# Selective scan in units of 1568 columns, with the decays in an SBUF ring and C spread over four PSUM banks

**Profiler page.** How to read it: one execution, slowest core, us unless ns; L and a number is a source line. 1 busy time by engine, 2 the same in 40 slices (tenths; PEclk the granted TensorE clock), 3 DMA queues, 4 the chain that set the end, 5 groups by cost and what they waited for, 6 DMA issues and landing times.

```text
span 884.6 us, 31576 instructions; the slowest of 8 cores (881.4 to 884.6 us)
## 1 busy us (share of the span) xinstructions
PE 765.4 (87%) x13480; PEld 623.2 (70%) x13480; DVE 578.6 (65%) x1697; ACT 386.1 (44%) x1459; POOL 328.4 (37%) x594
## 2 busy tenths in 40 slices
PE   0799999999999999999999997867777778878687
PEld 0788888888888888888887886534454555654456
DVE  5455544544444444444445554679999999999992
ACT  2433333333333333333332222266766767776562
POOL 2575411111111111111111110158776876876740
PEclk9955555555555555555555555879999999999999
DMA  8100000000000000000000000087444534544300
GB/s 261 45 4 3 3 3 3 4 3 3 4 3 4 3 4 3 3 4 3 3 3 4 3 3 2 2 215 221 153 121 153 159 96 153 148 131 145 74 28 27
DMA packets 8305, 48.90 MB, mean 55 GB/s; under 512 B 2052, under 2 KB 3556, under 8 KB 5092
## 3 DMA queue, kind: packets, MB, share of 16 engines
q1 hardware_dynamic: 7268, 46.56, 17.9%
q10 hardware_dynamic: 896, 0.33, 0.1%
HBM read 45.27 MB, written 1.61 MB: 53 GB/s over the span
## 4 chain that ended last, share of the span: by engine, by line
PE 58%; DVE 22%; issue 13%; ACT 5%; DMA 1%; POOL 1%; SPq 0%; DVEq 0%; POOLq 0%; ACTq 0%
PE ps L1231 17%; PE ps L1238 15%; PE ps L1213 11%; DVE arena L817 9%; DVE arena L820 9%; PE ps L1256 5%; PE ps L1272 4%; PE ps L1250 3%; DMA arena<-wh 1%; PE ps L1319 1%; ACT ps L1049 1%; DVE ps L647 1%; DVE arena L788 1%; DVE arena L829 1%; ACT h_terms L920 1%
## 5 line engine op out<-in xcount | busy, mean ns | idle before, releaser
L1231 PE MATMUL ps<-h_parts,wh_parts 128*128 128x4 f16 x4704 | 212.2, 169 | 6.1
L1238 PE MATMUL ps<-h_parts,wh_parts 128*128 128x8 f16 x4704 | 200.0, 168 | 0.1
L444 POOL COPY h_terms<-h_full 128x12 f32<-128x12 f32 x196 | 42.1, 215 | 404.7 <-DVE h_full L689 404.7
L1231 PEld LDWEIGHTS ps<-h_parts,wh_parts 128*128 128x128 f16 x4704 | 171.0, 104 | 20.6 <-DVE h_parts L687 1.3
L1238 PEld LDWEIGHTS ps<-h_parts,wh_parts 128*128 128x128 f16 x4704 | 170.8, 104 | 0.2 <-DVE h_parts L692 0.2
L647 DVE TENSOR_TENSOR_SCAN ps<-rz_factors,ps 128x48 f32<-128x48 f32 (+1 forms) x392 | 96.0, 245 | 103.4 <-PE ps L1238 103.0
L917 ACT ACTIVATE n_factors<-ps 128x12 f32<-128x12 f32 x196 | 37.7, 192 | 256.1 <-DVE ps L647 256.1
L1390 PE MATMUL ps<-arena,ident 128*128 128x196 f32 (+1 forms) x512 | 147.7, 422 | 0.6 <-DVE arena L829 0.6
L1213 PE MATMUL ps<-arena,wx_sb 128*128 128x108 f32 (+1 forms) x378 | 131.4, 462 | 2.5 <-POOL arena L383 1.5
L687 DVE TENSOR_TENSOR_SCAN h_parts<-h_factors,h_terms 128x48 f16<-128x48 f32 x196 | 51.2, 261 | 87.9 <-ACT h_factors L925 87.9
L1049 ACT ACTIVATE ps<-arena,abias,a 128x390 f32<-128x390 f32 x128 | 86.2, 677 | 50.9 <-DVE arena L820 27.2
(11 more groups left out here) (211 smaller groups left out, 1047.7 us busy)
## 6 DMA issues: line engine op xcount, KB each, us to landing
wx_sb<-b_by_state SPq DMA_DIRECT2D x8, 1568.0 KB, 8.6
wh_parts<-b_by_state SPq DMA_DIRECT2D x8, 1568.0 KB, 7.6
arena<-b_by_image SPq DMA_DIRECT2D x16, 784.0 KB, 10.5
wx_sb<-wx SPq DMA_DIRECT2D x3, 576.0 KB, 16.3
arena<-wh SPq DMA_DIRECT2D x3, 576.0 KB, 13.7
x_sb<-x_seq SPq DMA_DIRECT2D x3, 392.0 KB, 6.4
out<-xhat SPq DMA_DIRECT2D x1, 588.0 KB, 3.4
out<-xhat SPq DMA_DIRECT2D x3, 196.0 KB, 1.9
```

Of the source, the lines that this page charges most:

```text
L1231: pe.matmul(gate_slots(t, gate)[:, m * B:(m + 1) * B, S_HIGH], wh_parts[:, 1, gate, k, m * 128:(m + 1) * 128], h_parts[:, k * B:(k + 1) * ...
L1238: mm = pe.matmul(gate_slots(t, gate)[:, m * B:(m + 1) * B, S_LOW:S_HIGH + 1], wh_parts[:, 0, gate, k, m * 128:(m + 1) * 128], h_parts[:, k ...
```

**Starting point.**

| what | value |
|---|---|
| time, median of 3 runs (lowest to highest) | 886.09 us (885.75 to 886.75) |
| the profiled execution, span of its slowest core | 884.6 us |
| spans of the 8 cores in it | 881.4 to 884.6 us |
| busy in the whole span: PE, VectorE, ScalarE, GpSimd | 87%, 65%, 44%, 37% |
| VectorE busy in slices 31 to 39 of 40 | 90% or more |
| VectorE scans, both directions, 392 columns (192) | 175.8 us, 957 ns each |
| VectorE product with C, 784 columns (96) | 93.2 us, 971 ns each |

**Reference program.**

```python
x = x + recurrent_block(group_norm(x))        # a GRU over 196 tokens of each image, 384 channels
x = x + selective_scan_block(group_norm(x))   # the part that the change touches

def selective_scan(xs, dts, As, Bs, Cs, Dsk):        # 4 directions, 192 channels, 16 states, 196 tokens
    def step(h, inp):
        u_t, d_t, B_t, C_t = inp
        dA = jnp.exp(d_t[..., None] * As)            # the decay
        h = h * dA + (d_t * u_t)[..., None] * B_t[:, :, None, :]   # the drive is the second term
        y = jnp.einsum('bkcn,bkn->bkc', h, C_t)      # product with C, then the sum over states
        return (h, y)
```

**Patch.** A unit is now two groups, 1568 columns. VectorE issues one scan and one product with C for a unit, where it issued four scans and two products. The decays are written to a ring of three units in SBUF, in a buffer that shares its columns with weights and inputs used earlier; C of both groups of a unit is spread over PSUM banks 0 to 3. The ring of drives keeps its size, 6 groups or 3 units. TensorE spreads C for a unit, then sums both groups of the unit before. ScalarE's drain of the sums moves from group 1 to group 3. GpSimd's instructions are unchanged. The diff, cut to its core:

```diff
@@ -38,7 +38,10 @@
 GC = 4 * T
 RING = 6
 HALF_C = GC // 2
-DEC = 3
+HEAD_HALVES = 3
+SG = GRP // 2
+SC = 2 * GC
+DRING = 3
 KS = (0, 2, 1, 3)
 CHUNK = 16 * T
 EPS = 1e-5
...
@@ -174,6 +173,23 @@
...
+        early_used[0] = 0
+        decay_all = carve_early(DRING * (SC + 1))
+        decay = [decay_all[:, n * (SC + 1):(n + 1) * (SC + 1)] for n in range(DRING)]
...
@@ -183,7 +199,8 @@
         used[0] = 0
         wx_cols = wx_sb[:, :, :, :].rearrange("p a b c -> p (a b c)")
         wh_cols = wh_parts[:, :, :, :, :].rearrange("p a b c d -> p (a b c d)").bitcast(F32)
-        hb = [carve(GC) for _ in range(RING)]
+        h_ring = carve(RING * GC)
+        hb = [h_ring[:, q * GC:(q + 1) * GC] for q in range(RING)]
         b_chunk = [wx_cols[:, 0:CHUNK], wh_cols[:, 0:CHUNK], carve(CHUNK)]
         delta = [carve(TC) for _ in range(2)]
         du = [carve(TC) for _ in range(2)]
...
@@ -268,14 +285,14 @@
             if g < 8:
                 return (lambda a: a[:, 0:T2].unsqueeze(1).broadcast_to([128, 2, T2]),
-                        lambda bank: ps[:, bank:bank + 2, 0:T2],
                         lambda a: a.rearrange("p (m c) -> p m c", m=2))
             return (lambda a: a[:, T2:TC].unsqueeze(1).unsqueeze(1).broadcast_to([128, 2, 2, T]),
-                    lambda bank: ps[:, bank:bank + 2, 0:T2].rearrange("p m (q t) -> p m q t", q=2),
                     lambda a: a.rearrange("p (m q t) -> p m q t", m=2, q=2))
-        def half_cols(hf):
-            return slice(hf * HALF_C, (hf + 1) * HALF_C)
+        def supergroup(u):
+            q = u % (RING // 2)
+            return h_ring[:, q * SC:(q + 1) * SC]
         block = ctx.enter_context(nc.Block())
...
@@ -773,7 +790,8 @@
             dve.wait_ge(s["z_ready"], 2 * PAIRS)
             dve.wait_ge(s["xc_ready"], 2 * PAIRS)
-            dve.memset(ps[:, 0:DEC, 0:HALF_C + 1:T], 0.0).then_inc(s["d_zero"], 1)
+            for n in range(DRING):
+                dve.memset(decay[n][:, 0:SC + 1:T], 0.0).then_inc(s["d_zero"], 1)
             dve.wait_ge(s["a_exp"], 2)
             dve.tensor_scalar(a01[:, :], a01[:, :], -1.0, None, ALU.mult).then_inc(s["a_capped"], 1)
             dve.tensor_scalar(a2[:, :], a2[:, :], -1.0, None, ALU.mult).then_inc(s["a_capped"], 1)
...
@@ -805,41 +823,35 @@
                 dve.wait_ge(s["affine_done"], i * 2 + 2)
                 dve.tensor_tensor(yc, ysq, z_out[i], ALU.mult).then_inc(s["gated"], 1)
-            def scan(st, g, hf, G):
-                q = (st * GRP + g) % RING
-                bank = (2 * (st * GRP + g) + hf) % DEC
-                if hf == 0:
-                    dve.wait_ge(s["drive_ready"], G + 1)
-                dve.wait_ge(s["decay_ready"], G * 2 + (hf + 1))
-                h = hb[q][:, half_cols(hf)]
+            def scan(st, u, U):
+                h, a = supergroup(U), decay[U % DRING]
+                dve.wait_ge(s["decay_ready"], U * 4 + 4)
+                dve.wait_ge(s["drive_ready"], U * 2 + 2)
                 if KS[st] < 2:
-                    dve.tensor_tensor_scan(h, ps[:, bank, 0:HALF_C], h, 0.0, ALU.mult, ALU.add
-                        ).then_inc(s["scan_done"], 1)
+                    dve.tensor_tensor_scan(h, a[:, 0:SC], h, 0.0, ALU.mult, ALU.add).then_inc(s["scan_done"], 1)
                 else:
-                    dve.tensor_tensor_scan(h[:, ::-1], ps[:, bank, 1:HALF_C + 1][:, ::-1], h[:, ::-1], 0.0, ALU.mult, ALU.add
+                    dve.tensor_tensor_scan(h[:, ::-1], a[:, 1:SC + 1][:, ::-1], h[:, ::-1], 0.0, ALU.mult, ALU.add
                                            ).then_inc(s["scan_done"], 1)
-            def read_out(st, g, G):
-                _, bank, view = group_aps(g)
-                h = view(hb[(st * GRP + g) % RING])
-                dve.wait_ge(s["scan_done"], G * 2 + 2)
-                dve.wait_ge(s["c_ready"], G + 1)
-                dve.tensor_tensor(h, h, bank(3), ALU.mult).then_inc(s["readout_ready"], 1)
+            def read_out(U):
+                h = supergroup(U).rearrange("p (m c) -> p m c", m=4)
+                dve.wait_ge(s["scan_done"], U + 1)
+                dve.wait_ge(s["c_ready"], U + 1)
+                dve.tensor_tensor(h, h, ps[:, 0:4, 0:T2], ALU.mult).then_inc(s["readout_ready"], 1)
             def pair(i, head, last):
                 for st in range(K4):
-                    for g in range(GRP):
-                        G = i * (K4 * GRP) + (st * GRP + g)
-                        for hf in range(2):
-                            scan(st, g, hf, G)
-                        read_out(st, g, G)
-                        if (st, g) == (2, 1) and not head:
+                    for u in range(SG):
+                        U = i * (K4 * SG) + (st * SG + u)
+                        scan(st, u, U)
+                        read_out(U)
+                        if (st, u) == (2, 0) and not head:
                             normed(i - 1)
-                        if (st, g) == (2, 5) and not head:
+                        if (st, u) == (2, 2) and not head:
                             gated(i - 1)
-                        if g == 7 and not (last and st == K4 - 1):
+                        if u == 3 and not (last and st == K4 - 1):
                             log_parts(i * K4 + st + 1)
             for i in range(PAIRS):
...
@@ -1033,16 +1045,17 @@
                 act.wait_ge(s["soft_step"], P * 3 + 2)
                 act.activation(log_rounded, lnp, ACT.Ln).then_inc(s["soft_step"], 1)
-            def decays(P, st, g, hf, H, early=False):
+            def decays(P, st, g, hf):
                 k, b = KS[st], st % 2
-                bank = (2 * (st * GRP + g) + hf) % DEC
+                U = P * SG + g // 2
                 lo = 1 if k < 2 else 0
-                r = ps[:, bank, 0:HALF_C].rearrange("p (r t) -> p r t", t=T)[:, :, 1:T]
+                at = (2 * (g % 2) + hf) * HALF_C
+                r = decay[U % DRING][:, at:at + HALF_C].rearrange("p (r t) -> p r t", t=T)[:, :, 1:T]
                 if (g, hf) == (0, 0):
                     act.wait_ge(s["delta_ready"], P + 1)
-                if not early:
-                    act.wait_ge(s["scan_done"], H - (DEC - 1))
+                if U >= DRING and (g % 2, hf) == (0, 0):
+                    act.wait_ge(s["scan_done"], U - (DRING - 1))
                 if g < 8:
                     src = delta[b][:, 0:T2].rearrange("p (r t) -> p r t", r=2)[:, :, lo:lo + T - 1]
                     c = k * N + 2 * g + hf
...
@@ -1104,10 +1117,9 @@
                     ahead = not (last and st == K4 - 1)
                     for g in range(GRP):
                         for hf in range(2):
-                            H = i * (2 * K4 * GRP) + (2 * (st * GRP + g) + hf)
-                            if not (head and 2 * (st * GRP + g) + hf < DEC):
-                                decays(i * 4 + st, st, g, hf, H)
-                        if g == 1:
+                            if not (head and 2 * (st * GRP + g) + hf < HEAD_HALVES):
+                                decays(i * 4 + st, st, g, hf)
+                        if g == 3:
                             if st == 0 and not head:
                                 drain(i - 1, True)
                             if st == 2:
...
@@ -1372,12 +1384,13 @@
                     pe.matmul(ps[:, bank, 0:T], dt_w[:, k, 2, :], xdbl[:, T:T2], start=False, stop=True
                         ).then_inc(s["dt_ready"], 1)
-            def spread(g, b):
+            def spread(u, b):
                 rhs = bcs[b][0:96, :]
-                for m in range(4):
-                    n, kind = (2 * g + m // 2, m % 2) if g < 8 else (4 * (g - 8) + m, 2)
-                    mm = pe.matmul(ps[:, 3 + m // 2, m % 2 * T:m % 2 * T + T], sel[:, n, kind, :], rhs, start=True, stop=True)
+                for g in (2 * u, 2 * u + 1):
+                    for m in range(4):
+                        n, kind = (2 * g + m // 2, m % 2) if g < 8 else (4 * (g - 8) + m, 2)
+                        mm = pe.matmul(ps[:, 2 * (g % 2) + m // 2, m % 2 * T:m % 2 * T + T], sel[:, n, kind, :], rhs, start=True, stop=True)
                 mm.then_inc(s["c_ready"], 1)
             def reduce(st, g):
...
@@ -1455,19 +1468,21 @@
                     P1, k1 = i * K4 + (st + 1), KS[(st + 1) % K4]
                     ahead = not (last and st == K4 - 1)
                     for g in range(GRP):
-                        G = i * (K4 * GRP) + (st * GRP + g)
-                        opening = head and (st, g) == (0, 0)
-                        if g == 0:
-                            pe.wait_ge(s["parts_ready"], P + 1)
-                        if not opening:
-                            pe.wait_ge(s["readout_ready"], G)
-                        spread(g, st)
-                        if not opening:
-                            if (st, g) == (0, 1) and not head:
-                                pe.wait_ge(s["y_drained"], i * 4)
-                            if (st, g) == (2, 1):
```

(51 more changed lines are left out.)

**Effect.** The edit cost 10.4% of the run time.

The changed kernel takes 978.51 us (978.0 to 978.96), against 886.42 us beside it on the same chip: a ratio of 1.1044, 95% interval 1.1031 to 1.1057. It is slower by 92 us.

A forecast was written before the change was run, and what follows sets the result against it. Scans and GpSimd's drives were to exclude each other: 200 + 158 + about 11 = 369 us, about 372 with a last product and handovers, against 278; 94 us more, put at 88, giving 974 us, 80% range 942 to 995.

The forecast's parts named there:

- The sum of what cannot overlap: Scan stage: GpSimd's 200 us, 48 scans (158) and delta preparation (about 11) run one after the other, 369 us.
- handovers: Scan stage: with a last product, they raise the serial 369 us to about 372, in place of 278.
- free start: Start of the scan stage: work that finds no conflict takes some of the 94 us back, leaving 88.
- The saved overhead: VectorE: some 0.1 us for each of four instructions saved, 0.4 us a unit, 19 us over 48 units.
- Coarser waits: Scan stage: waits, ScalarE's softplus inside a unit among them, mostly vanish, as a unit now lasts 7 us.
- The way to the other side: VectorE's scan might share the port, excluding nothing: 886 - 19 = 867 us, some lost to waits; faster 0.09.
- The chance given to "faster": Whole kernel: chance 0.09 that the change makes it faster, against same 0.02 and slower 0.89.

**Why the time rose, and why the forecast of it was close.**

The main cause: the change moved the scan's decays from PSUM to SBUF. A VectorE scan with both operands in SBUF and a GpSimd instruction that reads SBUF exclude each other for their whole length, and GpSimd computes the drives of the same scans. What had run side by side now alternates, and the scan stage grew from 278.3 to 366.0 us. Two runs isolate it. With that move alone, in the kernel before, the time went from 886.2 to 985.4 us. With everything changed but the scan taking its first operand from PSUM, there a constant column, it was 914.1 in place of 978.5 us.

**The sum of what cannot overlap.** The forecast added GpSimd's 200 us of the stage, 48 scans (158) and 11 us of delta on VectorE, 3 us more for handovers, and put 372 us against 278, less 6 us for a free start: 88 us more. The stage took 366.0 us, 87.7 more. The step held. That its size was met to 0.3 us is in part luck, as two errors cancelled. A scan alone takes 3.42 us, where the forecast worked out 3.35 and added about 3.3, so 48 take 164 us, 6 more than the 158 in the sum. The measured terms, 200 and 164 and 11, make 375 us, 9 more than the stage took, where the forecast allowed 3 in all (6 for the free start, less 3 for handovers). The timeline shows that handovers overlap a little instead of costing time: a scan ended 3.28 us after a drive, and a GpSimd instruction of 0.55 us ended 0.35 us after a scan. The idea came from two rows of the kernel before, in which a VectorE product of two SBUF tensors took 1.79 and 1.80 us in place of 0.77 and ended 0.62 us after GpSimd's drive ended. That a scan behaves as this product does was inferred then and is measured now: a scan issued 1.70 us before a drive's end finished 3.28 us after it.

The Trainium skill states this rule on its page "SBUF — State Buffer", in the section "Who interferes with whom": a VectorE instruction with two SBUF inputs contends with a GpSimd instruction that reads SBUF, not with one that only writes it. The traces agree with both halves of it. With the drives replaced by fills, the fills took 751 ns each, the scans 3.53 us on the mean in place of 4.56, and a GpSimd addition that still read took 4.04 in place of 1.43 us.

**The saved overhead.** The forecast took 0.4 us a unit, 19 us in all. With the scan on PSUM, a scan and a product follow each other every 5.17 us (782.39 to 787.56 us of its timeline), where two groups before took 5.50 (803.05 to 808.55 us): 0.33 us a unit, 16 us. The step is right and slightly too large. The rows, first with the scan on PSUM, then before:

```profile
782.39 3.42 DVE L836 TENSOR_TENSOR_SCAN arena<-ps,arena 128x1568 f32<-128x1568 f32 x1 [1.50 <-POOL arena L515]
787.56 3.42 DVE L836 TENSOR_TENSOR_SCAN arena<-ps,arena 128x1568 f32<-128x1568 f32 x1
```

```profile
803.05 1.82 DVE L817 TENSOR_TENSOR_SCAN arena<-ps,arena 128x392 f32<-128x392 f32 x2
808.55 1.83 DVE L817 TENSOR_TENSOR_SCAN arena<-ps,arena 128x392 f32<-128x392 f32 x2
```

The saving is hidden in the changed kernel, as it lies on VectorE, and VectorE no longer sets the pace alone.

**Coarser waits, said to vanish behind the exclusion.** They do: moving ScalarE's side work to the ends of units changed the kernel by 0.7 us (978.5 to 977.8). A unit, said to last 7 us, lasted 7.6 on the mean (366.0 us for 48). But in themselves they are not small. With the scan on PSUM the same move gave 34 us (914.1 to 880.4). One scan now needs all four decays of its unit. ScalarE stopped in the middle of a unit for results of TensorE, which makes them only after spreading C and summing two groups; VectorE's wait for ScalarE ahead of its scans fell from 23.6 to 0.8 us with the move.

**The way to the other side, put at 867 us.** This is the step that failed. The forecast said that without the exclusion the saved overhead alone would give 867 us, "some of it lost" to waits. With the scan on PSUM the kernel took 914 us, so more than all of it was lost, and the kernel was still slower than before. VectorE waited 35.8 us ahead of its scans, where it had waited 2.0. Its 16 instructions that prepare delta, each from two SBUF tensors, took 1.34 us each in place of 0.77, 9 us more in all; with fills in place of drives they took 0.77 again, so in the coarser order they had come to lie beside drives. Only with the side work moved as well did it reach 880 us, 0.45% faster than before. So the change had two faults of different size. The chance given to "faster" rested on a time that the run without the exclusion missed by 47 us.

**What was missing from the total.** The forecast was 974 us, 4.5 below the measurement. The part behind the last product grew from 17.7 to 21.3 us, 3.6 us, and the first scan began 1.1 us later, less than the 2 us by which cores of one execution differ there; neither stood in the sum. The part behind the last product is 20.1 us with the scan on PSUM, 19.0 with the side work moved as well, and 17.7 as before where only the decays moved to SBUF, so most of the 3.6 us belongs to the units. The last sums, over two groups, begin only after the whole unit's product.

**What stays open.** TensorE's granted clock over the stage fell from 0.98 before to 0.83 in the changed kernel. With the scan on PSUM it was 0.88 and, with the side work moved as well, 0.95:

```profile
590.00:892.00 302.00, 230.10 (x1052) 165.86 (x1053) 268.25 (x112) 172.79 (x341) 199.44 (x122) 0.88 0.44 119
590.00:860.00 270.00, 211.03 (x1061) 153.92 (x1061) 265.46 (x112) 176.53 (x346) 201.53 (x123) 0.95 0.52 134
```

TensorE was busy for 77%, 67%, 76% and 78% of the stage in these four kernels, in that order. The identity sums took 422 ns on the mean before and 498 in the changed kernel. How much of the 28 us between 886 and 914 came by way of the slower clock was not measured apart from the waits.

**What to carry to other kernels.**

Before an operand of a VectorE instruction moves from PSUM to SBUF, ask whether the other operand is in SBUF and what GpSimd reads meanwhile; if both are true, add the times of these instructions on both engines, since they no longer overlap. Here two VectorE products in the old trace, which ended 0.62 us after a GpSimd drive where they last 0.77 us alone, were enough to foresee it. When units are made coarser, work for another stage that sat between two parts of a unit has to move behind the whole unit, and its price shows only once the larger bound is gone.

**What the runs showed of the hardware.**

- The exclusion goes by instruction, whichever engine came first: a scan issued 1.70 us before a drive's end finished 3.28 us after it, and a GpSimd subtraction of 196 columns took 3.08 us on the mean beside scans, 0.55 us alone. In one place of the timeline a waiting scan was passed by a second drive: issued at 698.48 us, it ended 3.28 us after the drive that began at 699.88.
- Time spent waiting for the other engine counts as busy time of the waiting instruction: GpSimd's busy time rose from 200.1 to 324.8 us for the same work. An instruction's mean has to be compared with its mean elsewhere before a busy share is believed.
- Smaller instructions did not help against it: with scans of 392 columns in SBUF the kernel took 985.4 us, with scans of 1568 columns 978.5 us.
- A scan of 1568 columns took 3.42 us with its first operand in PSUM, and the same 3.42 us with it in SBUF beside a GpSimd fill; the place of the operand cost nothing by itself.
